# First attention: scores six quarters behind the maxima, the maxima's small DMAs issued by ScalarE

**Profile.** One profiled execution on the slowest core, in us unless ns is written; L12 is line 12 of the kernel. 1 busy time (PEld: TensorE's weight loads), 2 busy tenths in 40 slices (PEclk: granted clock), 3 DMA queues, 4 the chain that ended last, 5 costly groups with the idle time before them and its releaser, 6 DMA issues.

```text
span 488.3 us, 6674 instructions
## 1 busy us (share of the span) xinstructions
PE 430.6 (88%) x2234; PEld 250.1 (51%) x2234; DVE 244.4 (50%) x551; ACT 170.1 (35%) x351; POOL 91.7 (19%) x102
## 2 busy tenths in 40 slices
PE   7677697999899897999999989899885769999994
PEld 5442322233422373577777647656664536666663
DVE  5358977688483247322222247875865213333332
ACT  2502455677468821213333561422022111111110
POOL 2751500000000001730000078200000600211112
PEclk9979989799999999999999999999995879999998
DMA  6992979565370000529993232530000451221000
GB/s 196 119 117 25 123 90 271 194 221 176 129 261 2 2 0 16 190 97 315 322 317 124 73 101 75 207 149 1 3 1 0 173 175 33 66 69 44 13 15 1
DMA packets 33408, 55.01 MB, mean 113 GB/s; under 512 B 5469, under 2 KB 22111, under 8 KB 33248
## 3 DMA queue, kind: packets, MB, share of 16 engines
q1 hardware_dynamic: 30480, 47.23, 36.3%
q0 software_dynamic: 2896, 7.36, 4.5%
HBM read 32.55 MB, written 16.54 MB: 101 GB/s over the span
## 4 chain that ended last, share of the span: by engine, by line
PE 72%; DVE 12%; DMA 5%; issue 4%; ACT 2%; SPq 2%; POOL 2%; POOLq 0%; DVEq 0%; ACTq 0%
PE ps L1357 46%; PE ps L1470 5%; DVE MX L1018 5%; PE ps L1417 4%; PE ps L1451 4%; PE ps L1570 2%; PE ps L1542 2%; PE ps L1664 2%; POOL sorted_x L678 2%; DMA R<-NMT 2%; DMA R<-R 1%; PE ps L1687 1%; PE ps L1343 1%; SPq L501 1%; PE ps L1373 1%
## 5 line engine op out<-in xcount | busy, mean ns | idle before, releaser
L1357 PE MATMUL ps<-R 128*128 (+1 forms) x520 | 158.2, 448 | 3.4 <-DVE R L1222 1.8
L1357 PEld LDWEIGHTS ps<-R 128*128 128x128 f32 x520 | 94.8, 192 | 40.2 <-issue 28.8
L1018 DVE TENSOR_REDUCE MX<-ps 128x1 f32<-128x512 f32 x128 | 79.9, 682 | 22.8 <-PE ps L1417 22.8
L787 ACT ACTIVATE R<-ps 128x512 f32<-128x512 f32 x128 | 67.2, 604 | 32.8 <-PE ps L1451 32.7
L1175 DVE TENSOR_TENSOR R<-ps,R 128x176 f32<-128x176 f32 (+1 forms) x38 | 18.2, 480 | 98.6 <-PE ps L1357 58.2
L1417 PE MATMUL ps<-R 96*128 96x512 bf16 x128 | 49.8, 404 | 13.6 <-issue 7.0
L678 POOL DMA_INDIRECT sorted_x<-rows_all,slot x24 | 24.1, 1003 | 179.0 <-DVE slot L1140 172.3
L1451 PE MATMUL ps<-R 99*128 99x512 bf16 x128 | 47.1, 393 | 3.6 <-DMA R<-NMT 3.0
L1357 PE MATMUL ps<-XT,R 128*128 128x512 f32 x88 | 39.1, 596 | 3.2 <-DVE R L1222 3.2
L855 ACT ACTIVATE R<-ps 128x176 f32<-128x176 f32 (+1 forms) x38 | 16.3, 428 | 67.2 <-PE ps L1357 67.2
L1417 PEld LDWEIGHTS ps<-R 96*128 96x128 bf16 x128 | 12.7, 101 | 50.4 <-issue 26.3
(11 more groups left out here) (195 smaller groups left out, 460.7 us busy)
## 6 DMA issues: line engine op xcount, KB each, us to landing
R<-in_ffn SPq DMA_DIRECT2D x16, 512.0 KB, 4.9
R<-in_ffn SPq DMA_DIRECT2D x20, 352.0 KB, 5.4
R<-R SPq DMA_DIRECT2D x48, 128.0 KB, 6.9
sorted_x<-blank SPq DMA_DIRECT2D x8, 514.0 KB, 3.9
R<-in_gate SPq DMA_DIRECT2D x1, 4096.0 KB, 14.5
R<-sorted_x SPq DMA_DIRECT2D x15, 257.0 KB, 2.9
sorted_x<-blank SPq DMA_DIRECT2D x12, 256.0 KB, 2.5
R<-sorted_x SPq DMA_DIRECT2D x23, 128.0 KB, 3.6
```

Source lines behind the costliest of these rows:

```text
L787: s.activation(PT[:, i % NPT, :], ps[:, bank, :], ACT.Exp, scale=1.0 / HD ** 0.5)\
L1018: v.reduce_max(MX[:, u, h, qt:qt + 1], ps[:, bank, :], AX.X).then_inc(drained[bank], 1)
L1357: ins = t_.matmul(out, lhsT, rhs, start=n == 0, stop=n == len(pairs) - 1, **kw)
```

**Old kernel.**

| what | value |
|---|---|
| median of three runs | 492.4 us (490.88 to 495.07) |
| the profiled execution | 490.01 us, span 488.3 us, mean granted clock 0.954 |
| busy over the span: PE, DVE, ACT | 430.6, 244.4, 170.1 us |
| first attention, roughly | 27 to 165 us |
| 106.95 to 119.50 us, one group: PE, DVE, ACT busy | 12.37, 11.13, 9.12 us |
| granted clock, 74.5 to 94.4 us; 94.4 to 106.95 us | 0.83; 1.00 |
| exponential of a score tile (L787), mean | 604 ns |
| maximum of a score tile (L1018), mean | 682 ns |
| DMA queues that carry the kernel's own transfers | q1 (hardware), q0 (software, GpSimd) |

**Reference program.**

```python
q = (x @ Wq.T + bq).reshape(B, S, NH, HD).transpose(0, 2, 1, 3)
k = (x @ Wk.T + bk).reshape(B, S, NH, HD).transpose(0, 2, 1, 3)
v = (x @ Wv.T + bv).reshape(B, S, NH, HD).transpose(0, 2, 1, 3)
scores = jnp.einsum('bhqd,bhkd->bhqk', q, k) / np.sqrt(HD).astype(jnp.float32)
probs = jax.nn.softmax(scores, axis=-1)
ctx = jnp.einsum('bhqk,bhkd->bhqd', probs, v)
x = x + ctx.transpose(0, 2, 1, 3).reshape(B, S, NH * HD) @ Wo.T + bo
```

**Change tried.**

`LAG` falls from 7 to 6. The three DMAs that write the maxima's rows of `QP` move from SyncE to ScalarE, right behind the copy to `NMT`; SyncE keeps its wait for that copy.

```diff
-LAG = 7
+LAG = 6
...
                 if "negmax" in w:
                     u = w["negmax"]
                     wait_drained(sp, ("nm", u))
-                    b, g = divmod(u, 4)
-                    for a in range(3):
-                        sp.dma_start(QP[b][KR + a:KR + a + 1, 4 * g:4 * g + 4, :]
-                                     .rearrange("a h (q t) -> a (h q) t", t=P),
-                                     NMT[16 * a:16 * a + 16, u % 2, :]).then_inc(negmax_loaded[u], 16)
                     if u < 2:
                         move_pair(4 + 2 * u)
...
                     s.activation(NMT[:, u % 2, :], ps[0:48, bank, 0:P // 2].bitcast(BF16), ACT.Copy)\
                         .then_inc(drained[bank], 1)
+                    wait_drained(act, ("nm", u))
+                    b, g = divmod(u, 4)
+                    for a in range(3):
+                        act.dma_start(QP[b][KR + a:KR + a + 1, 4 * g:4 * g + 4, :]
+                                      .rearrange("a h (q t) -> a (h q) t", t=P),
+                                      NMT[16 * a:16 * a + 16, u % 2, :]).then_inc(negmax_loaded[u], 16)
```

**Estimate beforehand.** The prediction took TensorE to bound the kernel once scores and maxima overlap. From 492.4 us it took 5 and 1.5 us gained and 5 us lost, giving 491, then set 490.0 us because the gain was surer; range 483 to 498.

**After the run.** Slower: a run takes 1.5% more time than it did.

| | before | changed |
|---|---|---|
| median | 492.4 us (5 runs) | 500.39 us (497.58 to 502.1, 5 runs) |
| ratio | | 1.0149, 95% interval 1.01 to 1.0198 |
| span of the profiled execution | 488.3 us | 495.7 us |

The change made the kernel slower by 1.5%. The first attention alone, from its first maxima matmul to its last product with V, went from 137.05 us (27.49 to 164.54 in the trace of before) to 143.62 us (27.23 to 170.85), which is 6.6 of the 7.4 us by which the span grew. The rest lies behind the attention and was not followed.

A forecast was written before the change was run, and what follows sets the result against it.

The forecast's parts named there:

- the gains which should have paid for it: Across the attention: 5 us gained at the one broken group and 1.5 us from removing a scores-only quarter.
- the group behind the weights: Group from 76.04 to 94.40 us, 5.8 us too long, TensorE waiting 2.97 us for the maxima's DMAs: 5 us gained.
- The loss from the hold: Three issues holding ScalarE before the next quarter's exponentials, with maxima arriving later: 0.8 us lost in each of six groups, 5 us.
- The 3.9 us from the copy to the arrival: In each group, three issues (1.8 us) plus landing (2.1 us), leaving about one quarter to spare instead of two.
- The removed quarter: Lag six removes one quarter holding only scores (0.97 + 0.99 us), lengthens an early quarter a little: 1.5 us gained.
- VectorE's work on context and maxima in one quarter: Both works now share a quarter, while their transposes no longer do; nothing was booked.
- the way to a slower kernel through the group behind the weights: Small DMAs still queue behind weights, the 2.97 us wait grows 2.8 us, other groups lose 5 us: 498.7 us.

**Why the prediction was wrong.**

It gave 490 us as the likeliest time, with a range up to 498; 500.4 was measured.

**The main cause of the slowdown** is that three DMA issues hold ScalarE for 1.79 us or more in each group, that at a lag of six quarters this hold falls where TensorE needs ScalarE at once, and that the gains which should have paid for it did not come. From the ninth product with V to the last the attention took 77.49 us instead of 71.20 (some 0.9 of the difference is no loss, as one more quarter with maxima lies there); with ScalarE issuing one DMA per group that stretch took 72.36 us, and with two idle issues added to that one 77.77. The two stretches before it changed by -0.35 and +0.63 us.

At a lag of seven the hold and the transposes of the context lie in one quarter, which takes 3.60 us with the hold or without it. At six the transposes move to the quarter before, which then takes 3.88 us, and the quarter with the hold takes 3.59 where one without it takes 2.85. A group of four heads lasts 13.16 us instead of 12.42. With ScalarE issuing but the lag left at seven the kernel took 490.0 us (ratio 0.994), with the lag alone changed 493.5 us (1.000), with both 500.4 us (1.015); with both but one issue per group instead of three 491.1 us (0.997), and with two idle issues added to that one 497.9 us (1.012).

Neither edit is free by itself. Behind the ninth product the attention lost 2.55 us with ScalarE issuing at a lag of seven, where some holds lasted 2.5 and 2.7 us, and 3.05 us with SyncE issuing at a lag of six (again with the 0.9 that is no loss), where the last two groups waited for landings. But ScalarE alone gained 4.8 us in the stretch with the group behind the weights, and the lag alone 3.4 us at the start; together they gained next to nothing in either.

**The loss from the hold was priced about right.** The prediction counted 0.8 us in each of six groups, 5 us, for the hold and the later arrival of the maxima together. Undisturbed groups in the middle lose 0.61 us against before the change, and nothing of it is a wait for the landing. The last two lose more: one hold there lasted 2.52 us, and the last group waits 1.08 us for the landing, which it does too with SyncE issuing at a lag of six (1.29 us). The 3.9 us from the copy to the arrival counted one issue twice, since the landing time runs from the start of the issue; in an undisturbed group it was some 2.9 us from the first issue to the last landing.

**The step that failed is that the gains were added as if they did not depend on one another.** The prediction booked 5 us for the one group whose small DMAs stood behind the weight pieces, if ScalarE's DMAs do not stand behind them. With ScalarE issuing at a lag of seven the gain came: TensorE waited nowhere for these DMAs, its granted clock stayed at 1.00 from 76.9 to 90.5 us, and the stretch with that group shortened by 4.8 us, from 31.26 to 26.44. But ScalarE's own queue met the condition only in part. The small DMAs of that group landed after 5.2 to 5.6 us, sooner than the 7.3 to 8.1 of before but far from the 1.7 of the quickest, and the last one only some 0.2 us before the score that needed it. The lag of six asks for the landing 2.84 us earlier, so in the changed kernel TensorE still waited 2.16 us, its granted clock was again 0.83 on average from 74.5 to 94.4 us, and the stretch took 31.89 us. One half of the change used up what the other half gave. The Trainium skill ("DMA: Bandwidth & Descriptors", section "Queues, rings and completion order") says that a DMA engine takes turns between the queues of SyncE and ScalarE packet by packet. The traces agree only in part: from ScalarE's queue the small DMAs of this group landed after 4.9 to 5.2 us in the changed kernel, but after 7.1 to 7.4 us with the transfers of parts held back, hardly sooner than from SyncE's queue. Why a queue of their own helped them no more than this stays open.

**The removed quarter was booked at 1.5 us and the changed kernel got next to none of it.** It was to come from the shorter lag, less a little for an early quarter. The small DMAs of the first group were now due at once, and SyncE, no longer busy with them, issued its transfers of parts in the same moment: the first score waited 3.58 us. With these transfers held back until the small DMAs had landed, the wait was 0.41 us and the first product with V came 4.5 us sooner relative to the first maxima; the kernel took 497.0 us (ratio 1.006). A part of the gain went into the wait of the group behind the weights, which grew from 2.16 to 4.07 us. What the removal gives where both harms are small is seen with one DMA per group, which waited 1.18 us at the first score: the start 3.7 us shorter, the stretch to the ninth product 0.9 us and the end 1.5 us longer, and no more than 0.3% over the whole kernel.

**What was right:** that VectorE's work on context and maxima in one quarter shows no cost (12.42 against 12.55 us per group without the hold), and the way to a slower kernel through the group behind the weights: with SyncE issuing at a lag of six that wait grew from 2.97 to 7.34 us, more than the 2.8 us that the prediction gave it. That way was not the one taken, though: in the changed kernel the wait shrank to 2.16 us. So the 498.7 us that the prediction worked out for it lies near the measured time by luck.

**What to carry to other kernels.**

A DMA issue is work of the engine that issues it: count some 0.6 us each, as measured here, on an engine that has a stage of the pipeline to run, and look at which quarter they fall in and what else TensorE has to do there. Slack between stages hides such holds, so do not take the slack away in the same step that puts the hold in, and do not add up the gains of two edits that live on the same slack. Where several small DMAs can be one, make them one: here one issue took 0.73 us instead of 1.79, and the kernel 491.1 us instead of 500.4; most of this, 6.8 us, came back when two idle issues were put behind that one DMA.

**What the runs showed of the hardware.**

- ScalarE ran none of its own instructions while it issued DMAs, in any of the five traces with such issues: they took 0.51 to 1.32 us each in the changed kernel, up to 1.5 us in the one with a lag of seven, much like SyncE (0.51 to 1.24 us). The Trainium skill ("DMA: Bandwidth & Descriptors", section "Issuing engines are not separate DMA queues") calls the time that an engine needs to start a DMA "usually small relative to the DMA itself"; here three starts took 1.79 us and a landing 2.9 us at the median, its own start included.
- The maxima's rows, as three DMAs per group, made 768 packets on ScalarE's queue in the whole kernel, as one DMA per group 408, by the pages of the two kernels.
- In both kernels with a lag of seven TensorE waits 4.2 us in group 1, where two tiny VectorE instructions take 1.63 and 2.09 us instead of 0.17 while GpSimd runs two additions, 4.31 us together. The timeline of the kernel with ScalarE issuing at a lag of seven:

```profile
57.42 4.31 POOL L661 TENSOR_TENSOR rows_all<-rows_all,R 128x1024 f32<-128x1024 f32 x2
58.00 1.63 DVE L1031 TENSOR_SCALAR NM<-MX 128x16 bf16<-128x16 f32 x1
59.67 2.09 DVE L1032 SCALAR_TENSOR_TENSOR nres<-MX,NM 128x16 f32<-128x16 f32 x1
61.79 0.17 DVE L1033 CAST NM<-nres 128x16 bf16<-128x16 f32 x1
...
62.84 0.61 PE L1418 MATMUL ps<-R 96*128 96x512 bf16 x1 [4.20 <-DVE MX L1019]
```

  In all seven traces each of these instructions that starts during one of the two additions ends 0.02 to 0.04 us after that addition. At a lag of six only one of them meets the second addition, and takes 0.64 us in the changed kernel; TensorE does not wait there, but waits 2.6 to 3.1 us for ScalarE a little earlier (at 57.60 in the changed kernel). How much this adds to the 3.7 us by which the start is shorter was not measured. That GpSimd is the cause was not tried; the overlap in time is all that the traces show.
